# First attention with the two heads of a pair on 64-row tiles of TensorE

## Chip, cores and metric

One Trainium2 chip, eight cores. Every core runs the same program on its own copy of the inputs. The metric is the device time of the slowest core in microseconds. PE is TensorE (PEld its weight loads), DVE VectorE, ACT ScalarE, POOL GpSimd, SP the engine that issues the transfers.

## The reference

Four stages: a causal attention with rotary embedding, a gated feed-forward layer, a second attention, and a mixture of experts. The change is in the first, `_L0_attn_ref`, for `B, T, D = 4, 1024, 128` and 16 heads of 64:

```python
q = jnp.einsum('btd,od->bto', x, wq); k = ...wk; v = ...wv     # to 16 heads of 64
q = apply_rotary_emb(q, cos, sin); k = apply_rotary_emb(k, cos, sin)
scores = jnp.einsum('bhid,bhjd->bhij', q, k) * scale
scores = jnp.where(causal, scores, -jnp.inf)
probs = jax.nn.softmax(scores, axis=-1)
out = jnp.einsum('bhij,bhjd->bhid', probs, v)                  # then wo
```

All of it is in float32.

## The kernel before

Every core computes the whole first attention: 4 batches times 8 pairs of heads, 32 pairs in all (`ALL`), one after the other. A pair's two heads take the two halves of the 128 partitions. The order of each engine's work is written out by hand, and semaphores join the engines.

For pair g the stages are these.

- Projection (`project`, four products of 512 columns, L431). DVE rotates the result (`turn`: two multiplications, two shuffles, two additions for the queries, and the same for the keys) into `qs` and `ks`, 128x1024 each. Values (`values`, L439) go through ACT into `v0`.
- Splitting. Fast products (type fp32r) take rounded operands. So ACT copies queries and keys to their rounded, high parts in `parts` (`high_part`, eight copies of 64x1024, L883), and DVE and POOL subtract to get the low parts (L1269, L1129). The stack of 128 rows for one head holds the head's high queries in one half and its low queries in the other (QA), against the high keys twice (KA). A second stack holds high queries and a row of minus the maxima (QB) against low keys and a row of ones (KB).
- Maxima (`max_scores`, 19 uses of a bank, L453, with a mask L456 on the diagonal). For each tile of 128 queries the product QA x KA gives a row per query, and DVE reduces it (L1379). The uses alternate between the two banks of `ms`. The maxima are turned (L464), negated by ACT (L908), and two DMAs bring them into QB as rows (L328, L330).
- Scores (`scores`, L479 and L481, mask L484), keys on the partitions. For each of 8 key tiles and each head, KA x QA and KB x QB go into `st[:, h]`: one buffer of 1024 queries for each head. Only queries from the tile's start on are computed, in halves of 512. ACT takes the exponential of a head's tile in one instruction (L936) into `p0`, four buffers, two for each head.
- Weights (`weigh`, L504): values times exponentials, into `av`. An fp32 product has two records for its two passes, and the heads take 64 columns of the array each. POOL adds the exponentials of the key tiles up (`add_keys`, L1141, L1142, L1149); `sum_keys` (L518) adds that over the partitions. The sums go by DMA to rows, DVE inverts them and scales the output (`scale_out`).

PE's order in a pair (`pair`): in step kt the scores of key tile kt + 1 (in step 7 those of the next pair's tile 0), with maxima of the next pair between them in steps 1 to 3 (`MAX_IN_STEP`), then the weights of tile kt. In step 0 the values of the next pair and the sums of the last one follow, in step 4 the turning of the maxima, and in steps 4 to 6 the projection of the pair after next. An exponential waits for the tile's scores, and for the weights and POOL's addition of the tile two before it. Scores of a head wait for the exponential of the same head one tile before. In some pairs an output projection (L531) or the norm of the next batch's tokens is added.

Of the kernel before, what the change touches and what calls it, by code (L numbers as in the profile page):

```python
# [26 lines left out]
P = 128  # L27
# [3 lines left out]
CH = 512  # L31
# [84 lines left out]
def max_uses():  # L116


    half = TILES // 2
    uses = []  # L120
    for h in range(2):
        for i in range(TILES - 1, half - 1, -1):
            uses.append(([(h, i, 0)], CH))
            if i >= half + 2:
                uses.append(([(h, i, 1)], (i - half + 1) * P))
    uses.append(([(h, half + 1, 1) for h in range(2)], 2 * P))
    for h in range(2):
        for i in (half - 1, half - 2):
            uses.append(([(h, i, 0)], (i + 1) * P))
    uses.append(([(h, 1, 0) for h in range(2)], 2 * P))  # L130
    uses.append(([(h, c * half, c) for c in range(CHUNKS) for h in range(2)], P))
    return uses

MAX_HEADS = [next(n for n, (tiles, _) in enumerate(max_uses()) if tiles[0][0] == h) for h in range(2)]
# [7 lines left out]
def block_program(nc, x_in, early, masks, late, rope, wl0, wffn, wmoe, out):  # L144
    with ExitStack() as ctx:
# [14 lines left out]
        ident_h = sb("ident_h", [P, P], BF16)  # L160
        mask_st = sb("mask_st", [P, P], BF16)
        mask_qk = sb("mask_qk", [P, P], BF16)
# [17 lines left out]
        ops0 = parts[:].rearrange("p (u k h) t -> p u k h t", u=2, k=4)  # L180
        QA, QB, KA, KB = 0, 1, 2, 3
# [15 lines left out]
        p0 = cut(4096, 4 * T).rearrange("p (k t) -> p k t", k=4)  # L197
        psum_keys = cut(8192, 2 * T).rearrange("p (h t) -> p h t", h=2)
        turned = extra[:].rearrange("p (j k c) -> p j k c", j=2, k=2)
        qs, ks = cut(10240, T), cut(11264, T)  # L200
        inv = cut(12288, T)
        sums = cut(13312, CH)
        outT = cut(13824, SLOTS * T).rearrange("p (k t) -> p k t", k=SLOTS)
        raw_masks = cut(10240, 2 * P)
# [54 lines left out]
        first_banks = bank + [st[:, k, c * CH:(c + 1) * CH] for k in range(2) for c in range(2)]  # L259
# [4 lines left out]
        w0_loaded, rows0_loaded = sem("w0_loaded"), sem("rows0_loaded")  # L264
# [10 lines left out]
        bank_free, first_free = [sem("bank0_free"), sem("bank1_free")], sem("first_free")  # L275
# [42 lines left out]
        def _(sp):  # L318
            def load_w0(g):
                sp.dma_start(w0[:].rearrange("p k c -> p (k c)"), wl0[g % PAIRS]).then_inc(w0_loaded, DMAS)  # L320
# [70 lines left out]
        def _(pe):  # L391
# [13 lines left out]
            def take_first(n):  # L405
# [4 lines left out]
                elif k < 2:  # L410
                    pe.wait_ge(*release[k])
# [1384 lines left out]
```

## Time and profile before

| | |
|---|---|
| time, median of 3 runs | 1724.45 us (1724.28 to 1724.58) |
| the profiled execution's own time | 1722.76 us |
| its span on the slowest core, core 0 | 1721.0 us (other cores 1713.0 to 1719.3) |
| mean granted TensorE clock of core 0 | 0.959 |
| chain that ended last | PE 62%, DVE 15%, ACT 12%, issue 6%, POOL 3%, DMA 1% |
| first and last L464 | 52.8 and 1221.5 us |

The profiled time is the span and 1.8 us around it. Busy times of an engine are unions of its instructions. A record of a product is about 0.17 us longer than the time until the next product can start. In a group, "x2 ... 64x1024" gives the number and the shape, then the busy time, the mean of one, the engine's idle time before them, and what ended it.

### The profile page before, as it was taken

The page shows a single profiled execution, that of the slowest core. Times are in us where ns is not written, and L with a number is a line of the kernel's source. Part 1 is how long each engine was busy: PE and PEld are TensorE (multiplying, and loading weights), DVE is VectorE, ACT ScalarE, POOL GpSimd, SP SyncE. Part 2 cuts the span into 40 slices and gives each one's busy share as a digit, 9 for nine tenths or more (in the row PEclk, how much of TensorE's full clock was granted, in tenths as well). Part 3 has the DMA queues.
Part 4 walks back from the last instruction along what each step waited for, and adds up shares of the span by engine and source line. Part 5 has one row for each costly group of instructions (what it writes and reads, how often), then busy time and mean ns, then how long its engine had stood idle before and what let it go on. Part 6 is the DMA issues. An engine that isn't in the chain of part 4 may idle for free.

```text
span 1721.0 us, 23434 instructions; the slowest of 8 cores (1713.0 to 1721.0 us)
## 1 busy us (share of the span) xinstructions
PE 1502.4 (87%) x8488; PEld 868.5 (50%) x8488; DVE 1172.6 (68%) x2212; ACT 867.4 (50%) x1206; POOL 904.8 (53%) x691
## 2 busy tenths in 40 slices
PE   3899999999999999999999999999968756999386
PEld 2455545555654555565555556655446524555255
DVE  5767777777787677777867777776346786555432
ACT  2456665556556655555666555566411134666132
POOL 4465666665666676566666766656723253331000
PEclk8999999999999999999999999999979888999789
DMA  3000000010000000100000000000104000000000
GB/s 99 5 15 22 18 23 18 18 31 18 18 19 18 23 18 19 30 19 18 18 19 23 18 19 22 21 24 18 40 13 137 0 0 1 1 2 2 0 1 6
DMA packets 15347, 35.98 MB, mean 21 GB/s; under 512 B 3392, under 2 KB 9216, under 8 KB 14848
## 3 DMA queue, kind: packets, MB, share of 16 engines
q1 hardware_dynamic: 15232, 34.49, 7.0%
q8 instruction: 67, 1.10, 0.3%
q14 instruction: 48, 0.39, 0.1%
HBM read 33.40 MB, written 0.52 MB: 20 GB/s over the span
## 4 chain that ended last, share of the span: by engine, by line
PE 62%; DVE 15%; ACT 12%; issue 6%; POOL 3%; DMA 1%; ACTq 0%; POOLq 0%; DVEq 0%
PE av L504 12%; PE ms L453 10%; PE st L479 7%; PE ms L431 7%; ACT parts L883 6%; PE st L481 6%; PE ms L531 3%; ACT area L936 3%; DVE mx L1379 2%; DVE area L1294 2%; PE ms L717 2%; PE ms L456 2%; PE st L826 2%; PE av L836 2%; DVE stats L1280 2%
## 5 line engine op out<-in xcount | busy, mean ns | idle before, releaser
L936 ACT ACTIVATE area<-st 128x512 f32<-128x512 f32 (+7 forms) x512 | 330.2, 647 | 413.1 <-PE st L484 251.1
L1379 DVE TENSOR_REDUCE mx<-ms 128x1 f32<-128x512 f32 (+3 forms) x596 | 375.8, 661 | 229.1 <-PE ms L453 175.6
L1149 POOL TENSOR_TENSOR area<-area 128x384 f32<-128x384 f32 (+5 forms) x384 | 450.4, 1198 | 90.8 <-ACT area L936 87.5
L479 PE MATMUL st<-parts 128*128 128x512 f32 (+3 forms) x768 | 343.5, 448 | 16.1 <-ACT area L936 16.1
L504 PE MATMUL av<-area 128*64 128x512 f32 (+3 forms) x1536 | 304.4, 503 | 0.7 <-ACT area L936 0.7
L1129 POOL TENSOR_TENSOR parts<-area,parts 64x1024 fp32r<-64x1024 f32 x64 | 159.6, 2493 | 251.4 <-ACT parts L883 239.8
L453 PE MATMUL ms<-parts 128*128 128x512 f32 (+1 forms) x755 | 253.9, 394 | 31.5 <-DVE mx L1379 23.2
L883 ACT ACTIVATE parts<-area 64x1024 fp32r<-64x1024 f32 x256 | 270.6, 1057 | 16.4 <-DVE area L1269 10.2
L481 PE MATMUL st<-parts 128*128 128x512 f32 (+3 forms) x768 | 266.1, 347 | 0.0
L1120 POOL TENSOR_TENSOR rstd<-var,neghalf 128x8 f32<-128x8 f32 (+3 forms) x34 | 48.8, 1436 | 352.6 <-DVE var L1286 352.5
L453 PEld LDWEIGHTS ms<-parts 128*128 128x128 f32 x755 | 129.5, 191 | 137.8 <-issue 61.3
L479 PEld LDWEIGHTS st<-parts 128*128 128x128 f32 x768 | 149.5, 195 | 91.5 <-issue 52.4
L1269 DVE TENSOR_TENSOR extra<-ms,area 128x1024 f32<-128x1024 f32 x128 | 150.5, 1214 | 43.2 <-PE ms L431 43.0
L481 PEld LDWEIGHTS st<-parts 128*128 128x128 f32 x768 | 146.1, 190 | 29.3 <-issue 21.8
L431 PE MATMUL ms<-xT,w 128*128 128x512 f32 x256 | 136.2, 638 | 5.2 <-DVE extra L1269 2.9
L1142 POOL TENSOR_TENSOR area<-area 128x896 f32<-128x896 f32 x64 | 134.5, 2102 | 0.1
L504 PEld LDWEIGHTS av<-area 128*64 128x64 f32 x1536 | 85.3, 135 | 78.0 <-issue 60.9
L484 PE MATMUL st<-mask_st,ident_h 128*128 128x128 bf16 x512 | 117.7, 230 | 0.0
L1563 DVE TENSOR_REDUCE mx<-ms 128x1 f32<-128x512 f32 x128 | 85.3, 688 | 32.7 <-PE ms L717 32.5
L1269 DVE TENSOR_TENSOR parts<-area,parts 64x1024 fp32r<-64x1024 f32 x64 | 92.5, 1446 | 2.8 <-ACT parts L883 0.7
L883 ACT ACTIVATE area<-ms 128x512 f32<-128x512 f32 (+1 forms) x100 | 56.7, 593 | 67.2 <-PE ms L518 27.1
L1269 DVE TENSOR_TENSOR area<-extra 128x512 f32<-128x512 f32 x128 | 89.2, 738 | 0.0
(167 smaller groups left out, 1874.7 us busy)
## 6 DMA issues: line engine op xcount, KB each, us to landing
area<-inverse SPq DMA_DIRECT2D x64, 256.0 KB, 4.0
w<-wl SPq DMA_DIRECT2D x32, 192.0 KB, 2.4
area<-wmoe SPq DMA_DIRECT2D x8, 514.0 KB, 13.0
sum_rows<-area SPq DMA_DIRECT2D x128, 2.0 KB
area<-late SPq DMA_DIRECT2D x1, 1622.5 KB, 9.2
x_all<-x_in SPq DMA_DIRECT2D x1, 1536.0 KB, 14.8
area<-rope SPq DMA_DIRECT2D x1, 1024.0 KB, 9.6
parts<-mrows SPq DMA_DIRECT2D x64, 4.0 KB
```

Of the source, the lines that this page charges most:

```text
L431: nc.tensor.matmul(take(j % 2), w0[:, kind, :], xT[:, batch_of(g) % 2, c * CH:(c + 1) * CH], start=True, stop=True).then_inc(full_dve, 1)
L453: mm = nc.tensor.matmul(to[:, k, :], ops0[:, u, QA, h, i * P:(i + 1) * P], ops0[:, u, KA, h, c * CH:c * CH + width], start=True, stop=True)
L479: nc.tensor.matmul(st[:, h, a:z], ops0[:, u, KA, h, kt * P:(kt + 1) * P], ops0[:, u, QA, h, a:z], start=True, stop=False)
L481: mm = nc.tensor.matmul(st[:, h, a:z], ops0[:, u, KB, h, kt * P:(kt + 1) * P], ops0[:, u, QB, h, a:z], start=False, stop=True)
L504: mm = nc.tensor.matmul(av[h * C0:(h + 1) * C0, a:z], v0[:, g % 2, kt, h * C0:(h + 1) * C0], p0[:, (2 * kt + h) % 4, a:z], start=(kt == 0) ...
L883: return nc.scalar.activation(dst, src, ACT.Copy)
L936: nc.scalar.activation(p0[:, (2 * kt + h) % 4, kt * P:T], st[:, h, kt * P:T], ACT.Exp, scale=SCALE0).then_inc(exps, 1)
L1129: nc.gpsimd.tensor_tensor(ops0[rows, u, KB, h, :], ks[rows], ops0[rows, u, KA, h, :].bitcast(F32), ALU.subtract).then_inc(klo_done, 1)
L1142: done = nc.gpsimd.tensor_tensor(total[:, P:T], p0[:, h, P:T], p0[:, 2 + h, P:T], ALU.add)
L1149: done = nc.gpsimd.tensor_tensor(total[:, cols], total[:, cols], p0[:, (2 * kt + h) % 4, cols], ALU.add)
L1269: return nc.vector.tensor_tensor(dst, a, b, op)
L1379: nc.vector.tensor_reduce(to, scores, AX.X, ALU.max).then_inc(*free)
```

## The change

The two heads of a pair stay in their 64 partitions. `QH`, `QL`, `KH`, `DH`, `DL` are 128x1024 arrays (two of each, for two pairs), and a product of head h reads rows 64h to 64h + 63 of both operands. The heads' products are issued in turn, into different banks.

- Maxima: high queries times high keys alone (before: whole queries times high keys), in 9 visits per pair instead of 19 uses. A visit takes both banks of `ms`, one for each head; one reduction reads both. A mask is two rounds of two small products instead of one product.
- Scores: `st_pair[c]` holds both heads' scores for half c of the queries. Key tile 0 computes the scores with three products (high x high, high keys x low queries, low keys x high queries) and a fourth that adds minus the maxima. A later key tile adds, into the same bank, three products with the difference between its keys and those of the tile before (`dk`). So scores of a tile wait for the exponential of the same half one tile before.
- An exponential is one instruction for both heads and one half: 12 per pair instead of 16.
- ACT's copies: three of 128x1024 instead of eight of 64x1024. POOL computes the differences and their low parts, and adds the exponentials of both heads in one instruction. DVE computes the queries' low parts in one.
- Order: maxima in steps 1 to 5, turned in step 5; values in step 4; projection in steps 5 to 7; `sum_keys` at the pair's end. The weights' DMA is two, one for queries and keys and one for values.

```diff
-MAX_IN_STEP = {1: (0, 7), 2: (7, 13), 3: (13, 19)}
-MAX_POINTS = 6
-TURN_MAXIMA = 4
+UNITS = [(kt, c) for kt in range(TILES) for c in range(kt // 4, CHUNKS)]
+PER_PAIR = len(UNITS)
+VISITS = [[(7, 0, CH)], [(7, 1, CH)], [(6, 0, CH)], [(5, 0, CH)], [(4, 0, CH)], [(3, 0, CH)],
+          [(6, 1, 3 * P), (4, 1, P)], [(5, 1, 2 * P), (1, 0, 2 * P)], [(2, 0, 3 * P), (0, 0, P)]]
+VISITS_IN_STEP = {1: (0, 0, 1), 2: (1, 0, 1), 3: (1, 0, 1), 4: (1, 0, 1), 5: (1, 0, 1)}
+TURN_MAXIMA, VALUES_AT = 5, 4
-PROJECT_IN_STEP = {4: (0, 2), 5: (2, 3), 6: (3, 4)}
-HIGH_AFTER = {1: (0, 1), 2: (2, 3), 3: (4, 5), 4: (6, 7)}
+PROJECT_IN_STEP = {5: (0, 2), 6: (2, 3), 7: (3, 4)}
+HIGH_AFTER = {(0, 1): 0, (1, 0): 1, (2, 1): 2}
...
+            def take_pair(g, n):
+                if g > 0:
+                    for k in range(2):
+                        take(k, by=(max_free, len(VISITS) * (g - 1) + n + 1))
+                    return ms_pair
...
+            def max_visit(g, n):
+                u = g % 2
+                if n == 0:
+                    pe.wait_ge(hi_done, HIGH_PARTS * g + 2)
+                to, off, last = take_pair(g, n), 0, [None, None]
+                for i, c, width in VISITS[n]:
+                    for h, r in enumerate(head_rows):
+                        last[h] = nc.tensor.matmul(to[:, h, off:off + width], QH[u][r, i * P:(i + 1) * P],
+                                                   KH[u][r, c * CH:c * CH + width], start=True, stop=True)
+                    off += width
+                    if i // 4 == c:
...
+                for h in range(2):
+                    last[h].then_inc(max_full[h], 1)
...
+            def scores(g, kt, c):
+                u, a, z, cols = g % 2, max(c * CH, kt * P), (c + 1) * CH, slice(kt * P, (kt + 1) * P)
...
+                before = PER_PAIR * g + unit(kt - 1, c) if kt else PER_PAIR * (g - 1) + (unit(3, 0) if c == 0 else unit(7, 1))
+                if before >= 0:
+                    pe.wait_ge(exps, before + 1)
+                products = [(DH[u][:, cols], QH[u]), (DH[u][:, cols], QL[u]), (DL[u][:, cols], QH[u])]
+                if kt == 0:
+                    products.append((ones_row[:], MR[u]))
+                for n, (k, q) in enumerate(products):
+                    if kt == 0 and c == 0 and n == 3:
+                        pe.wait_ge(rows0_loaded, 2 * DMAS * (g + 1))
+                    for h, r in enumerate(head_rows):
+                        last[h] = nc.tensor.matmul(st_pair[c][:, h, a - c * CH:CH], k[r], q[r, a:z], start=(kt == 0 and n == 0),
+                                              stop=(n == len(products) - 1), skip_group_check=True)
...
+                    for place, number in enumerate(VISITS_IN_STEP.get(kt, (0, 0, 0)) if coming else (0, 0, 0)):
+                        for _ in range(number):
+                            max_visit(g + 1, visit)
+                            visit += 1
+                        if place < 2:
+                            if kt + 1 < TILES and (kt + 1, place) in UNITS:
+                                scores(g, kt + 1, place)
+                            elif kt + 1 == TILES and coming:
+                                scores(g + 1, 0, place)
+                    for c in range(kt // 4, CHUNKS):
+                        weigh(g, kt, c)
+                    if kt == VALUES_AT and coming:
                         values(g + 1)
-                    if kt == 0 and g > 0:
-                        sum_keys(g - 1)
                     if kt == TURN_MAXIMA and coming:
                         maxima(g + 1)
...
+                sum_keys(g)
...
+            def exponentials(g, kt, c):
+                a, z = max(c * CH, kt * P), (c + 1) * CH
+                for h in range(2):
+                    act.wait_ge(st_full[h], PER_PAIR * g + unit(kt, c) + 1)
+                gone, tile = divmod(TILES * g + kt - 2, TILES)
+                if gone >= 0:
                     if tile == TILES - 1:
                         act.wait_ge(av_full, 2 * (gone + 1))
                     else:
                         act.wait_ge(weighed, (TILES - 1) * gone + tile + 1)
+                    act.wait_ge(added, (TILES - 1) * gone + max(tile, 1))
...
+                for kt, c in UNITS:
+                    exponentials(g, kt, c)
+                    if (kt, c) == (0, 1) and g > 0:
+                        drain_av(g - 1, 1)
+                        drain_sums(g - 1)
+                    if coming and (kt, c) in HIGH_AFTER:
+                        high_part(g + 1, HIGH_AFTER[kt, c])
+                    if (kt, c) == (VALUES_AT + 1, 1) and coming:
+                        values(g + 1)
+                    if (kt, c) == (TURN_MAXIMA + 1, 1) and coming:
+                        minus_maxima(g + 1)
...
+            def key_differences(g):
+                if g > 0:
+                    pool.wait_ge(klo_done, g)
+                    pool.wait_ge(hi_done, HIGH_PARTS * g)
+                pool.wait_ge(rope_done, 2 * CHUNKS * (g + 1))
+                nc.gpsimd.tensor_copy(dk[:, 0:P], ks[:, 0:P])
+                nc.gpsimd.tensor_tensor(dk[:, P:T], ks[:, P:T], ks[:, 0:T - P], ALU.subtract).then_inc(dk_done, 1)
+            def key_low_parts(g):
+                u = g % 2
+                pool.wait_ge(dk_done, g + 1)
+                pool.wait_ge(hi_done, HIGH_PARTS * (g + 1))
+                nc.gpsimd.tensor_tensor(DL[u], dk, DH[u].bitcast(F32), ALU.subtract).then_inc(klo_done, 1)
...
+                    nc.gpsimd.tensor_copy(psum_keys[:, :, 0:P], p0[:, 0, :, 0:P]).then_inc(pool_own, own.up())
+                    done = nc.gpsimd.tensor_tensor(psum_keys[:, :, P:T], p0[:, 0, :, P:T], p0[:, 1, :, P:T], ALU.add)
...
+                    if kt == 2 and g + 1 < ALL:
+                        key_differences(g + 1)
+                    if kt == 4 and g + 1 < ALL:
+                        key_low_parts(g + 1)
+                    add_keys(g, kt)
...
+                for n, tiles in enumerate(VISITS):
...
+                    for h in range(2):
+                        dve.wait_ge(max_full[h], len(VISITS) * g + n + 1)
+                    for i, c, width in tiles:
+                        k = i % 4 if c else i
+                        last = nc.vector.tensor_reduce(columns[:, c, :, k], source[:, :, off:off + width], AX.X, ALU.max)
```

## Rows read from the trace of the kernel before

**Rows 1.** The page, part 1: busy time, share of the span, instructions.

```profile
PE 1502.4 (87%) x8488; PEld 868.5 (50%) x8488; DVE 1172.6 (68%) x2212; ACT 867.4 (50%) x1206; POOL 904.8 (53%) x691
```

**Rows 2.** Windows, core 0: length, each engine's busy time, granted clock, DMA share.

```profile
955.12:991.41 36.29, 34.23 (x183) 18.71 (x181) 26.41 (x40) 21.53 (x30) 23.51 (x19) 1.00 0.07 21
...
1246.00:1254.00 8.00, 5.32 (x33) 2.54 (x36) 3.15 (x6) 2.51 (x7) 7.59 (x8) 0.87 0.00 0
```

**Rows 3.** Line L464 on PE: ns least, median, most; first and last start.

```profile
L464 PE MATMUL ms<-cst,mx x32: 269/277/278, 52.8 to 1221.5; 128*16 128x128 f32 x32
```

**Rows 4.** Timeline of PE, 955.1 to 992: start, length, line, idle before.

```profile
958.51 1.12 PE L431 MATMUL ms<-xT,w 128*128 128x512 f32 x2
...
967.05 1.94 PE L504 MATMUL av<-area 128*64 128x512 f32 x8
968.92 2.05 PE L439 MATMUL ms<-w,xT 128*128 128x128 f32 x16
971.90 1.07 PE L518 MATMUL ms<-area,ones 128*32 128x512 f32 x8 [0.93 <-ACT area L883]
...
973.59 0.40 PE L479 MATMUL st<-parts 128*128 128x512 f32 x1
973.82 0.39 PE L481 MATMUL st<-parts 128*128 128x512 f32 x1
...
979.00 0.47 PE L453 MATMUL ms<-parts 128*128 128x512 f32 x1 [0.64 <-DVE mx L1379]
...
979.52 0.48 PE L453 MATMUL ms<-parts 128*128 128x512 f32 x1
...
979.89 0.47 PE L479 MATMUL st<-parts 128*128 128x512 f32 x1
...
990.40 1.08 PE L504 MATMUL av<-area 128*64 128x512 f32 x4
991.41 0.28 PE L464 MATMUL ms<-cst,mx 128*16 128x128 f32 x1
```

**Rows 5.** Timeline of DVE, the same stretch.

```profile
961.48 2.34 DVE L1269 TENSOR_TENSOR extra<-ms,area 128x1024 f32<-128x1024 f32 x2
...
965.02 1.27 DVE L1269 TENSOR_TENSOR area<-extra 128x512 f32<-128x512 f32 x2
...
978.16 3.86 DVE L1379 TENSOR_REDUCE mx<-ms 128x1 f32<-128x512 f32 x6 [1.52 <-PE ms L453]
```

**Rows 6.** Timeline of all engines, 784 to 789, a pair behind an output projection.

```profile
784.32 4.54 DVE L1269 TENSOR_TENSOR parts<-area,parts 64x1024 fp32r<-64x1024 f32 x2
...
784.56 3.21 POOL L1129 TENSOR_TENSOR parts<-area,parts 64x1024 fp32r<-64x1024 f32 x1 [0.84 <-issue]
```

**Rows 7.** Groups by shape, 955.12 to 991.41: count, busy, mean ns, idle before.

```profile
L883 ACT ACTIVATE parts<-area 64x1024 fp32r<-64x1024 f32 x8 | 8.5, 1057 | 0.2
L1379 DVE TENSOR_REDUCE mx<-ms 128x1 f32<-128x512 f32 x12 | 8.1, 691 | 7.4 <-PE ms L453 6.8 <-PE ms L456 0.3
...
L1129 POOL TENSOR_TENSOR parts<-area,parts 64x1024 fp32r<-64x1024 f32 x2 | 4.7, 2370 | 9.6 <-ACT parts L883 9.4 <-POOL area L1142 0.2
...
L1142 POOL TENSOR_TENSOR area<-area 128x896 f32<-128x896 f32 x2 | 4.2, 2104 | 0.0
...
L1149 POOL TENSOR_TENSOR area<-area 128x512 f32<-128x512 f32 x2 | 2.5, 1282 | 0.0
...
L936 ACT ACTIVATE area<-st 128x1024 f32<-128x1024 f32 x2 | 2.0, 1022 | 2.4 <-PE st L481 2.4
...
L1269 DVE TENSOR_TENSOR area<-area 128x1024 f32<-128x1024 f32 x1 | 1.2, 1217 | 0.0
...
L936 ACT ACTIVATE area<-st 128x512 f32<-128x512 f32 x2 | 1.2, 597 | 3.3 <-PE st L484 3.3
...
L1141 POOL COPY area<-area 128x128 f32<-128x128 f32 x2 | 0.6, 292 | 0.2 <-POOL parts L1129 0.2
```

**Rows 8.** The page, part 6: a DMA's count, size, us from issue to landing.

```profile
w<-wl SPq DMA_DIRECT2D x32, 192.0 KB, 2.4
```

More of the change, by code:

```diff
@@ L113, in seen, with unit @@
         return self.n + more
[L116 to L136, printed above, removed]
+def unit(kt, c):
+    return UNITS.index((kt, c))
 def key_chunks(kt):
@@ L434, in values @@
             def values(g):
-                for half in range(2):
-                    to = take(1 - half, by=(values_ready, 2 * g + half + 1))
+                pe.wait_ge(wv0_loaded, DMAS * (g + 1))
+                for k in range(2):
+                    to = take(k, by=(values_ready, 2 * g + k + 1))
                     for i in range(4):
-                        k = 4 * half + i
-                        mm = nc.tensor.matmul(to[:, i * P:(i + 1) * P], xT[:, batch_of(g) % 2, k * P:(k + 1) * P],
+                        mm = nc.tensor.matmul(to[:, i * P:(i + 1) * P],
+                                              xT[:, batch_of(g) % 2, (4 * k + i) * P:(4 * k + i + 1) * P],
@@ L574, in _ @@
             values(0)
-            for n in range(len(max_uses())):
-                max_scores(0, n)
+            for n in range(len(VISITS)):
+                max_visit(0, n)
             maxima(0)
@@ L580, in _ @@
             pe.wait_ge(ops_prepared, 1)
-            for h in range(2):
-                for part in range(2):
-                    scores(0, 0, h, part)
+            for c in range(CHUNKS):
+                scores(0, 0, c)
             for g in range(ALL):
@@ L913, in drain_sums @@
                     act.wait_ge(sums_loaded, 4 * DMAS * g)
-                copy(sums, bank[1]).then_inc(sums_ready, 1)
+                copy(sums, bank[0]).then_inc(sums_ready, 1)
             def drain_x(b):
@@ L923, in drain_av @@
                 copy(outT[:, g % SLOTS, c * CH:(c + 1) * CH], av[:, c * CH:(c + 1) * CH]).then_inc(av_free, 1)
-            def exponentials(g, kt, h):
-                act.wait_ge(st_full, 2 * TILES * g + 2 * kt + h + 1)
-                before = (2 * TILES * g + 2 * kt + h - 4) // 2
-                if before >= 0:
-                    gone, tile = divmod(before, TILES)
+            def exponentials(g, kt, c):
+                a, z = max(c * CH, kt * P), (c + 1) * CH
+                for h in range(2):
+                    act.wait_ge(st_full[h], PER_PAIR * g + unit(kt, c) + 1)
+                gone, tile = divmod(TILES * g + kt - 2, TILES)
+                if gone >= 0:
                     if tile == TILES - 1:
@@ L963, in _ @@
             drain_x(0)
-            for n in range(8):
+            for n in range(2):
                 high_part(0, n)
@@ L1168, in _ @@
             apart(pool)
-            for h in range(2):
-                key_low_parts(0, h)
+            key_differences(0)
+            key_low_parts(0)
             for g in range(ALL):
```

296 lines of the change are left out of this document (115 added, 181 removed).

## The prediction

> **What bounds the kernel now.** I read the page first: in [rows 1] PE is busy 87% of the span, DVE 68%, POOL 53%, ACT 50%. Line L464, the turning of one pair's maxima, runs once per pair of heads: [rows 3] puts it at 52.8 to 1221.5 us, so 31 intervals take 1168.7 us. That is the stage that the change touches. The windows come next: an ordinary pair in [rows 2] takes 36.3 us with PE busy 34.2, DVE 26.4, POOL 23.5, ACT 21.5. PE bounds it. Last the timelines of PE and DVE in that pair [rows 4, 5] and its groups by shape [rows 7]: PE's idle times are short, 0.93 us behind a copy, 0.64 behind a reduction. Two things make them short: the scores of the two heads lie in two buffers, so one head's are made while ACT reads the other's, and the maxima rotate through two banks, so PE fills one while DVE reads the other. The change removes both.
>
> **PE's work.** A full product of 512 columns starts 0.23 us behind the last one (973.59 and 973.82 in [rows 4]). Before, a pair has 9 such widths per head: 36 for the scores, 18 for the maxima. After, if the two 64-row products of the heads run side by side, the scores take 3 x 9 + 2 for the row maxima, the maxima 9: 38 slots instead of 54, 3.7 us less. No row shows 64-row tiles, so bound it: the nearest are L504's products, two heads on 64 columns of the array each. Their four records for 512 columns take 1.01 us (990.40 to 991.41), where L431's two for one such product on the whole array take 1.12 less the 0.17 by which a record outlasts its product, 0.95 [rows 4]: two tiles side by side cost as one. The other end is one behind the other, 0.23 us more for each width. I take side by side. Masks: one costs 0.12 us now (L453 at 979.52 to the next L479 at 979.89, 0.37 for 0.23 of columns [rows 4]); 27 of them, 3.2 us. After there are 16 places with two rounds each, bounded by 0.12 and 0.24 (one or two of today's); I take 0.2, again 3.2 us. PE's work falls from 34.2 to about 30.5 us, which is hidden if other chains are longer.
>
> **Other engines' work, per pair.** ACT: eight copies of 1.06 us become three, 5.3 us less, on an engine with 14.8 us idle. DVE: 512 elements reduced cost 0.69, a 1024 element operation 1.22 [rows 7], so about 0.00103 per element; a visit of 2 x 512 costs 1.22, one behind another 0.08 less; the low parts 1.22 instead of 2.44. POOL: an addition costs 0.18 + 0.00214 per element (896 in 2.10, 512 in 1.28 [rows 7]); the joined one of key tile 1 has 1792, so 4.0 us, and tile 2's 1536, 3.5. New: differences, a copy of 0.3 and an addition of 2.1; low parts 2.4 instead of 4.7 [rows 7]. None of this bounds a pair by itself; the order does.
>
> **The chain of a pair after.** T0 is the end of sum_keys, which the change moves to the pair's end.
> - *To visit 2* (an exponential is named by key tile and half of the queries). sum_keys takes 1.0 (971.90, a record of 1.07 [rows 4]), so the last projection ends at T0-1.0 and its record and release are 0.3 later. DVE then has one multiplication (1.2), and from its end to that of the additions 2.5 (963.82 to 966.29 [rows 5]): the keys are turned at T0+3.0. (ACT could have come there by T0+2.65: sums' copy 0.6 and its start 0.13, queries' copy 1.06, exponential (1,0) of 2 x 384, between 0.60 for 512 and 1.02 for 1024 [rows 7], 0.81.) Then the keys' copy 1.06, exponential (1,1) 1.02 with two starts of 0.04: T0+5.15. POOL's joined addition of tile 1 may only start now: copy 0.35, addition 4.0. DVE's low part (T0+4.25 to 5.5) holds it up by 0.3. T0+9.85. Exponentials (2,0) and (2,1) reuse the buffer that it reads, so they wait for the whole: 0.60 + 1.02 and 0.05: T0+11.55. The scores of tile 3 accumulate onto those of tile 2 in the same banks and so wait for these: 0.05 + 0.70. Visit 2 is behind them on PE: T0+12.3. PE has only some 9 us of work in this stretch.
> - *The visits.* Each takes both banks, so it waits until DVE has read the one before. One of 512: wait to start 0.15 (the first reduction of 978.16 ends at 978.85 [rows 5], L453 starts at 979.00 [rows 4]), product to its end 0.47, DVE's start 0.04, reduction 1.22: 1.88. Three of these, 5.6. Visit 5 has a mask, +0.17: 2.05. Visit 6, two tiles of 384 and 128 with masks: 0.15, products and masks 0.95, 0.04, reductions 0.87 + 0.42: 2.4. Then the values (moved here) 2.05 (968.92 [rows 4]), their second copy 0.60, two starts 0.15 + 0.04: 2.8. Visit 7, reductions 0.61 + 0.69, 2.3; visit 8, like visit 6 with the small maximum 0.17 behind it, 2.6. Sum 17.8: the maxima are ready for PE at T0+30.1. The scores, weights and exponentials of tiles 4 and 5 lie beside this.
> - *From the maxima to the next T0*, all PE's: transposition with its start 0.3, four projections at 0.96, scores of tile 7 (three products of 128 columns at 0.12, masks 0.2, a change 0.06) 0.62 and of the next tile 0 (four of 512 in each half, 0.93, masks and a change 0.28) 2.14, weights of 256 and 128 columns 0.58 + 0.37 and 0.1 to enter each, sum_keys with its entry 1.1: 9.1. The last exponential and additions are hidden by the projections; the rows' two DMAs leave from T0+30.8 on and have until the fourth product of tile 0 at T0+35.5, nearly 5 us, where one of w takes 2.4 [rows 8]. The w load is now two DMAs behind other waits on SP's queue: queries and keys after T0+3 for a use at T0+30, values after the copies at T0+25 for a use a pair later. Both have over 20 us for that 2.4.
> Period 12.3 + 17.8 + 9.1 = 39.2 us against 36.3: 2.9 us longer though PE works 3.7 us less.
>
> **Sum, against the profiled run's 1722.8 us** (span 1721.0; the median shown, 1724.45, is 1.7 above it). Start: fewer copies let the first visits begin some 5 us earlier, but the keys' low parts now come behind the maxima (copy 1.06, POOL 2.4, then the turn), so I put the second L464 at 88 instead of 86.6: +1. Then 30 intervals at +2.9: +87. Pairs with an output projection hide 0.9 of the ACT part and those with token norms add 3: +2 together. The last pair has no visits and goes by POOL: its sum_keys comes 27 us after its L464, now 32: -5. Total +85: 1808 us. The mask ends move six places on the chain, 0.7 us a pair or 22 in all; latencies of 0.1 missed at some ten waits would add 30. So 1780 to 1845 for this case.
>
> **Two rules weighed.** In [rows 4] eight L504 records take 1.87 (967.05 to 968.92) and four take 1.01, so four more cost 0.86 and entering and leaving their tile shape 0.15. The Trainium skill (TensorEngine Tiling (Array Packing), Key Properties) says that a change of tiling mode drains the engine; the trace agrees with its 0.15. By that rule the three places where a projection or the values now stand beside 64-row products cost another 0.45 us a pair, 14 us in all, and the sum would be 1822. In [rows 6] two DVE subtractions of 1.22 each take 4.54 while a POOL one runs. The skill (SBUF — State Buffer, SBUF: two separate sides) says that a DVE operation with two SBUF inputs and a GpSimd one exclude each other for a whole instruction; that agrees, and stands beside the third rival.
>
> **Rivals.**
> 1. *Faster, PE still bounds* (0.12). The three stretches overlap more than I laid them, for instance if POOL's addition and DVE's reductions of two banks are cheaper by the element than today's. It decides once the chain falls below 36.3, so 2.9 us must go. For it: PE is the bound now. Against it: 9 us of the chain are ACT and POOL durations, 12 DVE's, all from rows. PE's 30.5 with today's 2.1 idle: 32.6, so -3.7 x 31 = -115: 1608.
> 2. *No change* (0.03): two of the visits' waits vanish and the chain comes out at 36.3: 1722.
> 3. *The port* (0.06). DVE's low part comes behind POOL's 4.0 us addition instead of ahead of it. It has 0.9 us to spare (4.25 against 5.15). Then visit 0's reduction waits until T0+12, visit 2 comes 1.9 us later, x 31: 1867.
> 4. *The 64-row tiles don't overlap* (0.05). On the chain 18 widths' worth of 0.23, 4.2 us a pair, 130 in all: 1938. For it: no row; against: L504.
> 5. *The clock* (0.04). At 1246 to 1254 the granted clock averages 0.87 of 2.4 GHz, some of it at 1.2, with PE busy 5.3 of 8 us, 66%; in the ordinary pair it is 1.00 at 94% [rows 2]. After, PE is busy 30.5 of 39.2, 78%, and no wait is longer than 2.2 us. At 0.87 the 15 us of PE on the chain grow by 2: 1870.
>
> **Numbers.** Forecast's case 0.70, rivals 0.12, 0.03, 0.06, 0.05, 0.04. Predicted is the likeliest, 1808. Faster 0.12, the same within 0.2% (3.4 us, about what a measurement of this kernel can tell) 0.03, slower 0.85. The range of 1755 to 1870 leaves out the faster case, the same, and the serial tiles, 0.20.
>
> **What would show it.** An L464 to L464 interval near 39.2 with PE busy near 30.5. POOL's addition of 128x1792 near 4.0 us, exponential 2 released by it, about 9.9 us behind sum_keys. PE idle before nearly every visit, released by DVE's reductions, about 1.3 us each, and before visit 7 by ACT's copy. 64-row products in twos with starts under 0.01 us apart. I am wrong if exponential 2 doesn't wait for POOL, if visits follow each other in under 1.8 us, or if PE is over 90% busy in a pair.

## Result and profile after

After the change the kernel takes 1886.87 us (median of 4 runs, 1885.39 to 1888.54) against 1724.5: 1.094 times as long, 95% interval 1.0921 to 1.0964. 1808 was predicted, with a range up to 1870: the direction was right, the time outside the range. The profiled execution took 1885.39 us, its span 1883.6 on core 4, 162.6 more than before. Some executions ran in a slower state, with the cores of one die granted a lower clock: the times of a kernel below are medians of all its runs, the ratios leave such executions out.

The page: span, part 1 (before: [rows 1]), part 4's engines, and one line of part 5.

```profile
span 1883.6 us, 27391 instructions; the slowest of 8 cores (1872.0 to 1883.6 us)
...
PE 1494.3 (79%) x10568; PEld 822.0 (44%) x10568; DVE 1082.3 (57%) x1954; ACT 664.8 (35%) x918; POOL 828.1 (44%) x460
...
PE 44%; DVE 20%; issue 18%; POOL 11%; ACT 5%; DMA 1%; DVEq 0%; POOLq 0%; ACTq 0%; SPq 0%
...
L1380 DVE TENSOR_REDUCE mx<-ms 128x2 f32<-128x1024 f32 (+1 forms) x376 | 351.7, 957 | 443.1 <-PE ms L466 247.5
```

No engine is busy longer than before. The chain that ended last has PE in it for 44% of the span (62% before), and DVE sat idle 443 us ahead of the maxima's reductions (229 before). That is the shape of a chain of waits, as forecast.

The turnings of the maxima (L474 now, L464 in [rows 3]) start at 44.7 and 1383.8 us: 31 intervals in 1339.1 us, where they took 1168.7. The 170.4 us more divide so: 21 ordinary intervals +4.53 each (95.1; in both kernels 3 of them transpose the next batch's tokens, and the 3 ahead of these scale them on DVE), 6 with an output projection +7.4 each (44.2), 3 with token norms +7.6 each (22.8), the first +8.2, because the first L474 comes 8.1 us sooner. What follows the last one is 0.3 us longer.

An ordinary pair, timeline of PE (start, busy, line, idle before and its releaser). T0, the end of sum_keys (L534), is put at 1049.87, where the next product starts; the record runs 0.07 beyond it:

```profile
1039.52 0.37 PE L474 MATMUL ms<-cst,mx 128*16 128x128 f32 x1 [0.96 <-DVE mx L1277]
1039.68 3.41 PE L437 MATMUL ms<-xT,w 128*128 128x512 f32 x4
...
1048.87 1.07 PE L534 MATMUL ms<-area,ones 128*32 128x512 f32 x8
...
1054.76 0.97 PE L497 MATMUL st<-parts 64*128 64x512 f32 x6 [0.73 <-ACT area L946]
...
1059.97 0.55 PE L497 MATMUL st<-parts 64*128 64x128 f32 x6 [1.83 <-ACT area L946]
...
1061.68 0.40 PE L458 MATMUL ms<-parts 64*128 64x512 f32 x2
...
1063.59 0.50 PE L458 MATMUL ms<-parts 64*128 64x512 f32 x2
...
1065.57 0.50 PE L458 MATMUL ms<-parts 64*128 64x512 f32 x2 [0.68 <-DVE mx L1380]
...
1071.99 2.02 PE L445 MATMUL ms<-w,xT 128*128 128x128 f32 x16 [0.55 <-DVE mx L1380]
...
1074.79 0.39 PE L458 MATMUL ms<-parts 64*128 64x256 f32 x2 [0.78 <-ACT area L893]
...
1077.14 0.69 PE L458 MATMUL ms<-parts 64*128 64x384 f32 x2 [1.02 <-DVE mx L1380]
...
1080.21 0.37 PE L474 MATMUL ms<-cst,mx 128*16 128x128 f32 x1 [0.27 <-DVE mx L1277]
```

and of POOL and ACT:

```profile
1054.77 0.46 POOL L1150 COPY area<-area 128x256 f32<-128x256 f32 x1 [9.78 <-ACT area L946]
1055.20 4.00 POOL L1151 TENSOR_TENSOR area<-area 128x1792 f32<-128x1792 f32 x1
...
1059.32 1.51 ACT L946 ACTIVATE area<-st 128x512 f32<-128x512 f32 x2 [4.61 <-POOL area L1151]
```

Read it along the forecast: POOL's joined addition starts at T0+5.3 (forecast 5.5 with its copy) and takes 4.00 us (4.0); ACT's exponentials of tile 2 wait 4.61 us for it; visit 2 starts at T0+11.8 (12.3); the visits at 1061.68, 1063.59, 1065.57 are 1.9 to 2.0 us apart (1.88); the maxima are ready at T0+30.3 (30.1), near by luck, as (b) is 0.5 shorter than forecast and the stretch behind it 0.7 longer. The next stretch misses: from the maxima to the next T0 the trace has 10.35 us, 9.1 was forecast. The first two projections, four records, take 3.41 us. In the trace before they took 1.88:

```profile
955.24 1.88 PE L431 MATMUL ms<-xT,w 128*128 128x512 f32 x4
```

The windows of the trace after show why (length, busy times of PE, PEld, DVE, ACT, POOL with counts, granted clock, DMA share, GB/s):

```profile
1039.52:1080.21 40.69, 33.47 (x245) 16.99 (x246) 24.27 (x33) 15.23 (x21) 21.49 (x11) 0.92 0.07 19
...
1060.00:1076.00 16.00, 12.63 (x118) 7.90 (x118) 6.50 (x7) 6.11 (x8) 14.26 (x6) 1.00 0.02 5
...
1077.00:1083.50 6.50, 6.10 (x21) 2.53 (x21) 3.19 (x5) 0.27 (x1) 1.14 (x1) 0.50 0.01 3
```

From 1076.8 to 1083.6 the clock granted is 0.50, 1.2 GHz, just behind the visits and their pauses; elsewhere in this pair, but for the first 3.1 us, it is whole. Of the 40.7 us, 2.0 are lost by that: 1.5 from the maxima to T0, where PE's own work is the chain, and 0.5 between visit 2 and the maxima (18.5 us, 18.0 in pairs where the clock was whole there). Between the first and the last turning the clock is at that level for 240 us; before the change it was for 3.4 us.

### The profile page after: what moved, and what is told of

Same layout as the page of the kernel before. It is cut to its first block, busy times and chain, and to the rows that moved or that the text cites. A ratio compares the mean times of both kernels' runs of the same rounds, so it can differ in the third digit from the quotient of the medians.

```text
span 1883.6 us, 27391 instructions; the slowest of 8 cores (1872.0 to 1883.6 us)
## 1 busy us (share of the span) xinstructions
PE 1494.3 (79%) x10568; PEld 822.0 (44%) x10568; DVE 1082.3 (57%) x1954; ACT 664.8 (35%) x918; POOL 828.1 (44%) x460
## 4 chain that ended last, share of the span: by engine, by line
PE 44%; DVE 20%; issue 18%; POOL 11%; ACT 5%; DMA 1%; DVEq 0%; POOLq 0%; ACTq 0%; SPq 0%
DVE mx L1380 13%; PE ms L437 7%; POOL area L1151 7%; PE ms L458 6%; PE st L497 6%; PE av L520 4%; PE ms L445 3%; ACT area L893 2%; ACT area L946 2%; DVE area L1302 2%; PE ms L727 2%; PE st L836 2%; POOL rstd L1126 2%; PE av L846 2%; PE av L762 1%
## 5 line engine op out<-in xcount | busy, mean ns | idle before, releaser
L1380 DVE TENSOR_REDUCE mx<-ms 128x2 f32<-128x1024 f32 (+1 forms) x376 | 351.7, 957 | 443.1 <-PE ms L466 247.5
L1157 POOL TENSOR_TENSOR area<-area 128x1536 f32<-128x1536 f32 (+2 forms) x192 | 402.0, 2094 | 311.0 <-ACT area L946 301.4
L946 ACT ACTIVATE area<-st 128x1024 f32<-128x1024 f32 (+3 forms) x384 | 301.7, 807 | 597.2 <-PE st L504 410.5
L497 PE MATMUL st<-parts 64*128 64x512 f32 (+3 forms) x2304 | 318.1, 384 | 92.8 <-ACT area L946 92.6
L497 PEld LDWEIGHTS st<-parts 64*128 64x128 f32 x2304 | 190.4, 196 | 229.3 <-ACT area L946 110.0
L458 PE MATMUL ms<-parts 64*128 64x512 f32 (+1 forms) x752 | 164.3, 440 | 117.1 <-DVE mx L1380 88.9
L458 PEld LDWEIGHTS ms<-parts 64*128 64x128 f32 x752 | 84.7, 201 | 222.8 <-DVE mx L1380 171.6
L1151 POOL TENSOR_TENSOR area<-area 128x1792 f32<-128x1792 f32 x32 | 133.4, 4169 | 0.0
L1350 DVE STREAM_SHUFFLE extra<-extra 128x512 f32<-128x512 f32 x128 | 88.5, 741 | 0.0
L1142 POOL TENSOR_TENSOR parts<-extra,parts 128x1024 fp32r<-128x1024 f32 x32 | 75.6, 2362 | 12.3 <-ACT parts L893 12.3
## 6 DMA issues: line engine op xcount, KB each, us to landing
area<-wmoe SPq DMA_DIRECT2D x8, 514.0 KB, 12.3
```

The lines of the kernel that those rows point to most:

```text
L458: last[h] = nc.tensor.matmul(to[:, h, off:off + width], QH[u][r, i * P:(i + 1) * P], KH[u][r, c * CH:c * CH + width], start=True, stop=True)
L497: last[h] = nc.tensor.matmul(st_pair[c][:, h, a - c * CH:CH], k[r], q[r, a:z], start=(kt == 0 and n == 0), stop=(n == len(products) - 1), ...
L946: nc.scalar.activation(p0[:, kt % 2, :, a:z], st_pair[c][:, :, a - c * CH:CH], ACT.Exp, scale=SCALE0).then_inc(exps, 1)
L1151: done = nc.gpsimd.tensor_tensor(psum_keys[:, :, P:T], p0[:, 0, :, P:T], p0[:, 1, :, P:T], ALU.add)
L1157: done = nc.gpsimd.tensor_tensor(psum_keys[:, :, cols], psum_keys[:, :, cols], p0[:, kt % 2, :, cols], ALU.add)
L1350: nc.vector.stream_shuffle(turned[:, j % 2, 1], turned[:, j % 2, 1], SWAP).then_inc(dve_own, own.up())
```

## Experiments

The table cuts an ordinary pair at its three joints: maxima to T0 (a), T0 to visit 2 (b), visit 2 to the next maxima (c). It gives each where the clock was whole, and how long the clock was at half (0.50) between the first and last turning of the profiled execution. Ratios are to the kernel before, run on the same chip. The runs are explained one by one below.

| kernel | time | ratio (95%) | a | b | c | half clock |
|---|---|---|---|---|---|---|
| forecast | 1808 | | 9.1 | 12.3 | 17.8 | 0 |
| changed | 1886.9 | 1.094 (1.092 to 1.096) | 10.4 as it ran, at half clock in part | 11.8 | 18.0 | 240 |
| e1_warm | 1856.2 | 1.076 (1.072 to 1.080) | 8.9 | 11.8 | 18.1 | 100 |
| e2_values0 | 1761.1 | 1.020 (1.017 to 1.024) | 8.9 | 11.8 | 15.2 | 122 |
| e3_p3 | 1766.3 | 1.024 (1.021 to 1.027) | 8.9 | 9.8 | 18.1 | 115 |
| e5_halfcols | 1761.1 | 1.020 (1.017 to 1.023) | 8.9 | 11.8 | 14.9 | 117 |
| e4_roots | 1886.8 | 1.096 (1.094 to 1.098) | 8.9 | 11.8 | 18.0 | 237 |
| e10_roots_order | 1872.6 | 1.087 (1.085 to 1.089) | 8.9 | 11.8 | 18.0 | 220 |
| e7_bankwise | 1775.9 | 1.031 (1.029 to 1.033) | 8.8 | 11.8 | 15.3 | 117 |
| e6_combo | 1751.2 | 1.017 (1.015 to 1.019) | 8.9 | 10.8 | 15.4 | 145 |
| e8_all | 1677.1 | 0.974 (0.972 to 0.976) | 8.9 | 10.4 | 14.5 | 38 |
| e9_order | 1684.6 | 0.975 (0.970 to 0.980) | 8.9 | 10.4 | 14.5 | 54, and 134 at 0.81 |
| e11_two_buffers | 1676.6 | 0.973 (0.972 to 0.975) | 8.9 | 11.8 | 13.2 | 25 |
| e12_best | 1675.9 | 0.973 (0.971 to 0.974) | 8.5 | 10.4 | 14.5 | 43 |

**The clock.**

```diff
+EXTRA = {4: 2, 5: 1, 6: 3, 'values': 2, 7: 3, 8: 4}
+                        nc.tensor.matmul(st_pair[0][:, h, :], QH[g % 2][r, 0:P], KH[g % 2][r, 0:CH], start=True,
+                                         stop=True, skip_group_check=True)
```

> The changed kernel with 15 more pairs of 64-row products of 512 columns in every pair of heads, all into two banks that hold nothing at that time: 2 ahead of visit 4, 1 ahead of visit 5, 3 ahead of visit 6, 2 ahead of the values, 3 ahead of visit 7, 4 ahead of visit 8. Their results are never read. Each takes 0.23 us, so they fill pauses of 0.68, 0.25, 0.79, 0.55, 0.78 and 1.02 us that PE has there and add about 3.4 us of its work. Theory clock: what made an ordinary interval 40.7 us and not 39.2 is that PE runs 6.6 us of it at half clock, behind these pauses. With the pauses filled the half clock goes: ordinary intervals of 39.2 to 39.5 us, special ones 1.5 to 3 us shorter, 1835 to 1855 us in all. Theory chain alone: the clock is not what costs; more work on PE gains nothing, 1880 to 1900 us.

Measured: 1856.2 us, ratio 1.076 against 1.094, at the edge of what the clock theory gave; chain alone is out. The half clock fell from 240 to 100 us. Two pairs of e1_warm one behind the other, windows:

```profile
711.00:749.70 38.70, 34.61 (x275) 18.25 (x275) 24.19 (x33) 15.23 (x21) 21.53 (x11) 1.00 0.07 20
749.70:789.90 40.20, 36.19 (x275) 18.78 (x276) 24.20 (x33) 15.23 (x21) 21.48 (x11) 0.96 0.08 20
```

The first line is the chain of the change at whole clock: with 30 more products in it this pair takes 38.7 us, 2 us less than the 40.7 of the changed kernel. Five of the 31 intervals are like it. The second line has 3.4 us at half clock, behind POOL's addition, a pause the extra products don't reach, and is 1.5 us longer; most ordinary pairs are like that one. The stretch that had missed:

```profile
749.73 0.27 PE L482 MATMUL ms<-cst,mx 128*16 128x128 f32 x1 [0.96 <-DVE mx L1287]
749.86 1.95 PE L438 MATMUL ms<-xT,w 128*128 128x512 f32 x4
```

Two projections in 1.95 us, and (a) in 8.9. The Trainium skill (TensorE: Matmul & The Clock Gate, Part 1: The HAM clock gate) says that a gate grants PE full or half pulses by how busy it has lately been; the trace agrees: 0.50 is granted behind a row of pauses of 0.25 to 1.8 us, and 1.00 in the pair above in which they were filled.

**Three edits on the chain.** The values back in step 0:

```diff
-TURN_MAXIMA, VALUES_AT = 5, 4
+TURN_MAXIMA, VALUES_AT = 5, 0
```

> The changed kernel with the next pair's values taken in step 0 (as before the change) and not in step 4. Theory visit chain: between visits 6 and 7 stand the values, their copies by ACT and two starts, 2.8 us that nothing else covers (visit 6 at T0+19.8, visit 7 at T0+24.9, where visits without them are 2.0 to 2.3 apart). In step 0 the 2 us of PE work lie in a stretch in which PE has 9 us of work in 12, and ACT's two copies ahead of its wait for POOL. So 2.8 us less per pair, 31 pairs: about -85 us, 1790 to 1810. Rival, the visits are covered by something else (POOL's additions or scores of later tiles): the wait moves and less than 25 us are gained, 1860 or more.

Measured: 1761.1 us, 29 better than the best that was forecast. (c) fell from 18.0 to 15.2, the 2.8 of the theory; half clock fell from 240 to 122 us as well, which the forecast had left out; the wait for ACT's copies was one of the pauses.

A third exponential buffer:

```diff
+            return p0_two[:, n] if n < 2 else third if written else third.bitcast(F32)
...
-                gone, tile = divmod(TILES * g + kt - 2, TILES)
+                gone, tile = divmod(TILES * g + kt - 3, TILES)
-HIGH_AFTER = {(0, 1): 0, (1, 0): 1, (2, 1): 2}
+HIGH_AFTER = {(0, 1): 0, (1, 0): 1, (3, 1): 2}
```

> The changed kernel with three buffers for the exponentials instead of two (the third lies in the last two slots of the operands' tensor and is written in their rounded format, so every third key tile's exponentials are rounded) and ACT's copy of the key differences moved from behind exponential (2,1) to behind (3,1). Theory POOL on the chain: exponentials (2,0) and (2,1) no longer wait for POOL's joined addition of 128x1792 (about 4 us); exponential 3 waits for it now, but it comes later anyway, so visit 2 comes at T0+8 and not T0+11.8, and pairs with token norms or an output projection, where POOL's power stands ahead of that addition, gain as much or more. 3 to 4 us less per pair: -95 to -125 us, 1760 to 1790. Rival, the wait comes back whole one tile later, at exponential 3 and the visits behind it: less than 30 us gained, 1855 or more.

Measured: 1766.3 us, inside. (b) fell from 11.8 to 9.8, less than the 3 to 4 forecast, as two exponentials and the scores between them stand there in any case. In token and output projection pairs (b) fell by 4.4 and about 3 us, and the half clock from 240 to 115 us.

Half of the maxima's columns:

```diff
-                        last = nc.vector.tensor_reduce(columns[:, c, :, k], source[:, :, off:off + width], AX.X, ALU.max)
+                        last = nc.vector.tensor_reduce(columns[:, c, :, k], source[:, :, off:off + width // 2], AX.X, ALU.max)
```

> The changed kernel with each of DVE's reductions reading only the first half of its columns (leaves out the other half of the keys from the row maxima). A reduction of 2x512 falls from 1.23 to about 0.70 us. Theory visit chain: seven visits (2 to 8) stand in a row, each waiting for the reduction of the one before, so 7 x 0.53 or 3.7 us less per pair, less what the smaller ones save: -3.4 us, 31 pairs: -105 us, 1770 to 1790, with the visits 1.45 us apart instead of 1.98. Rival, PE's own work or POOL sets the pace there: less than 40 us gained, 1845 or more, and PE's pauses ahead of the visits only shrink.

Measured: 1761.1 us, 9 better than the best that was forecast. (c) fell by 3.1, and visits came 1.5 to 1.8 us apart instead of 1.9 to 2.0. The reductions thus lie on the visits' chain, though DVE is busy only 24 of 40 us.

**Pairs with norms.** POOL's power behind the addition:

```diff
-                    if kt == 1 and (g > PAIRS and g % PAIRS in (2, 3) or g % PAIRS == PAIRS - 4 and batch_of(g) + 1 < B):
+                    if kt == 2 and (g > PAIRS and g % PAIRS in (2, 3) or g % PAIRS == PAIRS - 4 and batch_of(g) + 1 < B):
```

> The changed kernel with POOL's power for the token norms and the output projection's norms behind the joined addition of key tile 1 and not ahead of it; it concerns the nine pairs in which such a power stands there. Theory special pairs: their extra length (49.5 us against 42.3 before the change, 45.0 against 37) comes from the power of 2.55 us, which itself waits for DVE's moments, standing ahead of the addition for which exponential 2 and visit 2 wait. Behind it the addition starts some 3 us earlier: 3 us less in each of nine pairs, -25 to -35 us, 1850 to 1860; ordinary intervals stay at 40.7. Rival, DVE's own moments and scalings of 4 to 5 us are what delays those pairs: less than 10 us gained.

Measured: 1886.8 us, nothing gained; in output projection pairs (b) stayed at 19.8 to 20.4. In a pair with token norms, POOL and DVE of e4_roots:

```profile
576.77 3.98 POOL L1151 TENSOR_TENSOR area<-area 128x1792 f32<-128x1792 f32 x1
580.72 2.62 POOL L1126 TENSOR_TENSOR rstd<-var,neghalf 128x8 f32<-128x8 f32 x1
```

```profile
576.81 5.03 DVE L1277 TENSOR_TENSOR area<-area 128x1024 f32<-128x1024 f32 x1
581.76 1.22 DVE L1277 TENSOR_TENSOR parts<-area,parts 128x1024 fp32r<-128x1024 f32 x1
582.90 1.21 DVE L1380 TENSOR_REDUCE mx<-ms 128x2 f32<-128x1024 f32 x1
```

The addition does start 5.2 us behind T0 and not 8.3 as in the same pair of the changed kernel. But DVE's multiplication, elsewhere 1.23 us, starts 0.04 behind it and takes 5.03, until 1.1 us after the addition's end; the first visit's reduction comes at T0+11.4 instead of T0+7.6, and PE waits 5.0 us for it ahead of visit 1. This is rival 3 of the prediction, in the pairs where the moments make DVE late. The Trainium skill (SBUF — State Buffer, SBUF: two separate sides) says that such a DVE operation and a GpSimd one exclude each other for a whole instruction; the trace agrees, with 5.03 us beside an addition of 3.98. (In one of the three token pairs DVE's operation on the variances, L1294, is the one that waits: 3.93 us instead of 0.17.)

So the low parts were moved ahead of the moments on DVE too:

```diff
-                if half_out:
-                    attention_out(g % PAIRS - 2)
-                if next_tokens:
-                    moments(TILES, lambda i: x_all[:, (batch_of(g) + 1) * TILES + i, :])
                 if g >= 2:
                     scale_out(g - 2)
                 if g + 1 < ALL:
                     query_low_parts(g + 1)
+                if half_out:
+                    attention_out(g % PAIRS - 2)
+                if next_tokens:
+                    moments(TILES, lambda i: x_all[:, (batch_of(g) + 1) * TILES + i, :])
+                if g + 1 < ALL:
                     maxima(g + 1)
```

> The changed kernel with POOL's power behind the joined addition (as in the run that had this alone) and, in DVE's order, the scaling of outputs and the queries' low parts ahead of the norms' moments and the attention output's, so that they are read before POOL's addition starts. Theory port: alone, the moved power gained nothing because a DVE multiplication then met POOL's addition and took 5.03 us instead of 1.23, and visit 0's reduction stood behind it. With both moved, the three token pairs lose their 3.1 us and the six output projection pairs 1 us: T0 to visit 2 falls from 15.4 to about 12.5 in the first, 20.2 to 19 in the others: -12 to -20 us, 1865 to 1873. Rival, moments and scalings delay these pairs wherever they stand: within 6 us of the changed kernel.

Measured: 1872.6 us, 14 less. (b) fell from 15.4 to 13.6 in token pairs (12.5 expected) and from 19.8 or 20.2 to 18.7 or 18.8 in output projection pairs (19.4 in one). No large DVE operation meets POOL's addition any longer. What is left of the wait in a token pair is the port again, on a small operation of the norms:

```profile
570.51 3.98 POOL L1151 TENSOR_TENSOR area<-area 128x1792 f32<-128x1792 f32 x1
...
572.67 1.85 DVE L1294 TENSOR_SCALAR var<-mv 128x8 f32<-128x8 f32 x1
574.43 1.21 DVE L1380 TENSOR_REDUCE mx<-ms 128x2 f32<-128x1024 f32 x1
```

L1294 takes 0.17 us in the changed kernel. Here it ends with POOL's addition, and the first reduction stands behind it.

**Visits bank by bank.**

```diff
+                for h, r in enumerate(head_rows):
+                    if g > 0:
+                        take(h, by=(max_free, 2 * (len(VISITS) * (g - 1) + n) + h + 1))
...
-                        last = nc.vector.tensor_reduce(columns[:, c, :, k], source[:, :, off:off + width], AX.X, ALU.max)
+                            last = nc.vector.tensor_reduce(columns[:, c, h, k:k + 1], source[:, h, off:off + width], AX.X, ALU.max)
```

> The changed kernel with the maxima's visits taken bank by bank: each head's products wait for that head's bank alone and stand together, DVE reduces one head at a time and gives its bank back at once (so the products of the two heads no longer stand side by side there). Same results. Theory pairwise visits: a visit needs both banks, so PE's product and DVE's reduction alternate, 1.98 us a visit; bank by bank PE fills one while DVE reads the other, and a visit costs DVE's two reductions, 2 x 0.69 less their overlap, 1.3 to 1.4 us. Seven of them on the chain: -4 us a pair, 31 pairs -125 us, 1750 to 1780, though DVE has more to do. Rival, the release latencies come twice as often and the products of the heads one behind the other eat the gain: less than 40 us gained, 1845 or more.

Measured: 1775.9 us, inside. (c) fell by 2.7 where the clock was whole, not by 4. In an ordinary pair, the rotation that the change gave up was worth that much; DVE's busy time rose by 0.9 us (24.27 to 25.13).

**Together.** Values in step 0, third buffer, power moved:

> The changed kernel with three of the edits together: values in step 0, three exponential buffers with the differences' copy behind (3,1) (every third key tile's exponentials are rounded), and POOL's power behind the joined addition. Theory one chain: the gains lie in different places of the same chain (values 2.8 us between visits 6 and 7, POOL 2 us ahead of visit 2, 3 us in nine pairs) and add up, so ordinary intervals at full clock fall from 38.7 to about 34, with 3.4 us of half clock costing 1.5 more: 1640 to 1690. Rival, PE becomes the bound at once (30.6 us of work and its waits): no better than the best of them alone, 1735 or more.

Measured: 1751.2 us, in the rival's range, but PE bounds only a part: it is busy 30.3 of 35.1 us in a pair at whole clock. The single gains don't add up: with the values in it, (b) holds 10.8 us in which PE waits 0.3, so the third buffer is worth 1.0 us and not 2.0. In (c) PE still waits 4.5 of 15.4 us, and 145 us of half clock remain.

With the visits bank by bank:

> The same three edits and the visits bank by bank (every third key tile's exponentials are rounded). Theory chain: with the visits at 1.4 us each the visit chain is shorter than PE's work, PE bounds a pair again at 31 to 33 us (36.3 before the change), and its clock stays full: 1580 to 1640. Rival, a fourth wait takes over (the copies of ACT, DVE at 30 us of a pair, POOL at 27): above 1660.

Measured: 1677.1 us, 2.6% faster than before the change, but above the forecast. No fourth wait took over: PE does bound a pair again (33.7 us), only its busy time is 32.3 us and not 30.6: the heads' products of the maxima no longer stand side by side.

With the order of e10_roots_order on DVE:

> The best kernel so far (values in step 0, three exponential buffers, power behind the addition, visits bank by bank; every third key tile's exponentials are rounded), with that same order on DVE. Theory port: T0 to visit 2 falls from 14.6 to about 11.5 us in token pairs, from 18.5 to 18 in output projection pairs: -8 to -14 us, 1663 to 1669. Rival, as above: no gain, 1673 or more.

Measured: 1684.6 us; the three executions behind the ratio took 1671, 1680 and 1689, so it is not to be told from e8_all. (b) in token pairs fell from 14.6 to 12.0, as wanted, a gain that is lost in the spread. On the profiled core three pairs near the start were granted 0.81 of the clock; that is the 134 us of the table, and two of them took 37.3 us where 33.7 is usual.

With two exponential buffers again:

> The kernel of the run before with two exponential buffers as in the changed kernel and the differences' copy in its old place (nothing is rounded that is not in the changed kernel). Theory POOL on the chain: exponential 2 waits for the joined addition again, visit 2 comes at T0+11.8 instead of T0+10.4: an ordinary pair of 35.1 at full clock and 1.5 more where the pause brings 3.4 us of half clock: +45 to +80 us over the run before, 1710 to 1750. Rival, the visits bank by bank absorb it: under +25 us.

Measured: 1676.6 us (1676.4 to 1676.7). The theory fell, its rival holds: (b) is 11.8 again, (c) is 13.2. Two pairs, windows of e11_two_buffers:

```profile
916.80:950.60 33.80, 32.28 (x245) 16.95 (x245) 24.85 (x45) 15.14 (x21) 21.36 (x12) 1.00 0.09 23
950.60:984.50 33.90, 32.30 (x245) 17.05 (x246) 24.97 (x45) 15.14 (x21) 21.49 (x12) 1.00 0.09 23
```

PE is busy 32.3 of 33.9 us. What waits for POOL in (b) is made up in (c): PE idles 1.0 us more in (b) than in e8_all and 0.9 less in (c). This kernel has the change's 64-row tiles and key differences and reduces each head's maxima by itself; it rounds nothing that the change doesn't, and takes 0.973 of the time before the change.

One projection ahead of the turning of the maxima, with three buffers:

```diff
-PROJECT_IN_STEP = {5: (0, 2), 6: (2, 3), 7: (3, 4)}
+PROJECT_IN_STEP = {5: (1, 2), 6: (2, 3), 7: (3, 4)}
...
+                    if kt == TURN_MAXIMA and further:
+                        project(g + 2, 0)
                     if kt == TURN_MAXIMA and coming:
                         maxima(g + 1)
```

> The kernel with three buffers and the new order on DVE, with one projection of the pair after next ahead of the turning of the maxima. Theory: PE's last long pause in a pair, 1.2 us ahead of the turning, is filled by 0.23 us of columns and the first half of DVE's multiplication comes sooner, and the half clock behind this pause goes: -0.3 us in each ordinary pair and -1.5 in the six or seven that had 3.4 us of half clock: -10 to -25 us, 1640 to 1660. Rival, the rows' maxima come later by as much as the pause was filled and the scores of the next tile 0 wait for them: no gain.

Measured: 1675.9 us, no gain to be told from e11_two_buffers or e8_all. Ordinary pairs are 33.4 us, 0.3 less, as expected. But the six intervals at and ahead of a token transposition took 36.0 to 40.8, where e8_all has 34.3 to 35.1. At the transposition PE now waits for DVE, which still has the bank of the projection that was moved:

```profile
853.02 1.80 PE L433 MATMUL ms<-cst,y 128*128 128x128 f32 x8 [1.66 <-DVE extra L1284]
```

It is so in all three, and in none of e8_all. In the intervals ahead of it a projection waits 2.5 us for the same multiplication (0.6 in e8_all). In five of the six, 3.4 to 10.2 us at half clock follow.

## Why the prediction was wrong in size

- *What sets a pair's time*: right. PE lost work and the chain grew. e2_values0, e3_p3, e5_halfcols and e7_bankwise each took one link of it away or shortened it and gained 111 to 126 us.
- *(b), 12.3 us*: 11.8 measured; POOL's 4.0 to the hundredth. The turned keys were a little sooner, and DVE's low part ended at T0+5.1, ahead of POOL's addition, so that the 0.3 put down for it didn't come.
- *(c), 17.8 us*: 18.0.
- *(a), 9.1 us*: 8.9 at whole clock, in every kernel that left it alone. The 0.45 us a pair for changes of tiling shape, weighed and left out of the sum, can't be told in these: (a) and (c) are 26.9 together, as forecast without it.
- Together 38.7 where 39.2 was forecast, so +2.45 on an ordinary pair and not +2.9. That the 64-row products of the heads stand side by side (mostly 3 to 4 ns apart in the trace) was right too.
- *The failed step is rival 5*: the clock was set aside with 0.04, because no wait was longer than 2.2 us and PE's share of the window with clock 0.87 [rows 2] was 66% against 78% expected. The sum has no term for it. It is no alternative to the main case but comes on top of it: 40.7 at 6.6 us of half clock, 42.7 at 12.0. Of the +4.53 of an ordinary interval 2.45 is the chain and 2.1 the clock, 44 us over 21; the rival's own price, 2 us a pair, was about right, its chance was not. The chain's links were priced at whole clock though pauses between them were part of the forecast.
- *Special pairs*: +2 was forecast beyond the chain's 2.9, over nine of them. They cost 67.0 in all; 28 were forecast, 39 less. In output projection pairs PE works 7.4 us on the projection behind T0 and (b) is 19.8 or 20.2, 8.0 to 8.4 above an ordinary one; the chain starts behind that work, where 36.3 and 42.3 before the change were 6.0 apart. I had subtracted 0.9 as hidden ACT work. In token pairs (b) is 15.4, +3.6, near the 3 that was forecast. The rest of both is again half clock, 8.6 to 11.3 us in each of these intervals. With (a) and (c) at whole clock, 8.9 and 18.0, they would take about 46.9 and 42.3 us and not 49.7 and 45.0, an estimate from the table; so some 25 of the 39 us are the clock too.
- *The port, rival 3*: not in ordinary pairs, as forecast (DVE's low part ends ahead of POOL's addition). In output projection pairs DVE's low part (1.42 us) had started 0.3 us ahead of the addition, which took 4.95; e4_roots shows DVE waiting out the whole addition.
- *Start and end*: the second turning at 86.8 (88 forecast). The last pair's sum_keys came 31.4 us behind its turning, not 27: its POOL additions were as late as before the change (32), so the 5 us weren't won.
- In sum: of 162.6 us, 85 were forecast; the clock in ordinary pairs is 44 of the missing 78, special pairs 39 (some 25 of them the clock), the end 5; the start and the chain's 0.45 a pair went the other way by 11.

## What to carry over

If a change turns a stream that keeps an engine full into a chain with pauses, price the chain at both levels of the clock: here 3.4 us at half clock cost 1.5 us where PE's own work was the chain and 0.5 where other engines were in it, and a link taken out of the chain gave back its own length and about a third or more again as the half clock went (2.8 us in each of 31 pairs are 87 us, and e2_values0 gained 126; 3.1 are 96, and e5_halfcols gained 126). Where two small buffers are merged so that one instruction reads both, the rotation is lost; that was 2.7 us a pair, where parting the reductions again cost DVE only 0.9 us of work. Gains from separate edits on one chain add up only until the stretch they lie in is full of the bound engine's work.

## What the runs showed of the hardware

- Two 64-row products of 512 columns, on the two halves of the rows, start mostly 3 to 4 ns apart and together occupy 0.23 us, as one product of 128 rows did.
- At half clock PE's products take nearly twice as long (two projections in 3.41 to 3.71 us against 1.95), while DVE's pair of reductions beside them (768 columns, the last visit) took 1.29 us as at whole clock; with its pauses filled (e1_warm, 34.6 us busy in 38.7) the clock stayed whole in that pair.
- A DVE multiplication of two operands in SBUF took 5.03 us instead of 1.22 when POOL's addition of 3.98 us had started 0.04 us ahead of it; an operation on 8 elements per partition took 1.85 instead of 0.17 (e10_roots_order), and POOL's addition 4.95 instead of 4.00 when DVE had started 0.3 us ahead.
- POOL's power of 8 elements per partition takes 1.64 to 2.62 us; an addition of 896 takes 2.10.
